# Transformer layer with mixture of experts on one core: loads, constants and first products placed anew

## The chip, the core and the metric

The kernel runs on one core of one Trainium2 chip. The metric is the device time of one execution in microseconds (us), as the median of several runs; lower is better. The engines are TensorE (PE), VectorE (DVE), ScalarE (ACT), GpSimd (POOL, here called Pool) and SyncE (SP), which issues most transfers. Each engine takes its own instructions strictly in the order written, and waits on counting semaphores.

## The reference

```python
x = L0_attn_x                                   # (8, 1024, 256) float32
xn = _layernorm(x, axis=-1)
x = x + _L0_attn_ref(xn, w_qkv, w_o) + _L0_ffn_ref(xn, rw1, rb1, rw2, rb2, ew1, eb1, ew2, eb2)
# attention: 16 heads of 16, causal softmax of q.k / sqrt(256), times v, times w_o
# ffn: logits = relu(xn @ rw1 + rb1) @ rw2 + rb2; top 2 of 8 experts, softmax of the two;
#      each expert takes its first 1024 tokens; h = relu(token @ ew1 + eb1); h @ ew2 + eb2,
#      weighted and summed back at the token's place
```

## The kernel before

The 8192 tokens go in 16 blocks of 512 (phase 1, `NB` = 16), then attention and experts go in 32 units of one batch element and four heads each (phase 2, `U` = 32). Float32 products are made of three passes with high and low parts (`mm3`, `pass3`).

**Phase 1, block n.** VectorE takes the statistics of x (`statistics`), Pool raises the variance to the power -1/2 (`inverse_deviation`), VectorE normalises into xn (`normalize`). TensorE transposes xn (`transposes`); ScalarE copies the high part out (`high`), VectorE subtracts the low part (`low`). TensorE then runs, in this order: eight groups of six products of rw1 (m = 0 to 7), whose results ScalarE sends through bias and relu; the transposes of block n+1; two groups for v; the products with rw2, which VectorE copies to `ltp`; the first q/k tile; the sum of the logit parts (line 1451), which waits for that copy; three more q/k tiles. The results use a ring of four banks, so each group waits until its bank's last content has been read. Group 4 of a block thus waits for the relu of group 0.

VectorE's order within block n is: two remainders of block n-1 (`rest`), the expert weights (`weights`), the normalisation of block n+1, the places in the experts' lists (`positions`), the low parts, the statistics of block n+2, the copy `ltp`, remainder 0, the choice of the experts (`choice`). Pool makes the third part of each q/k tile (`third`) and scatters the block's rows to the experts' buffer (`scatter`).

SyncE's program of phase 1 is the loop at the end of the function `_(sp)`: `loads` (x of block n+2, and in every other block a copy of x to the output), then `stores` (v and the parts of the four q/k tiles, each when its third part is done). After block 3 it loads the stacked parts of k and q of batch 0, groups 0 and 1 (`load_stack`, six transfers of 128 KB each, four calls), the first expert's weight and v of group 0.

**Products for the maxima.** The softmax needs an upper bound per query, so each unit first has 48 score products (`s1_chunk`, STEP1) whose maxima VectorE takes (`reduce`). Those of unit u+1 run in unit u. Those of unit 0 and the first of unit 1 run in phase 1: `EARLY` names the blocks that take six each (two at group 4, two behind v, two behind the rw2 products). `AHEAD` is by how many unit 1's are ahead. The first of them waits for both stacks of group 0 (`qk_ready[0]`, 12 transfers).

**Phase 2.** A unit has 48 slots: a score product (`s2_chunk`), which ScalarE turns into exps, a product for the maxima of the next unit, the products with v (`av_step`), and slices of the expert work that `plan` deals out. The expert work of a chunk is T (transposes of its rows), H0 to H3 (first layer), S0 and S1 (second layer, whose results VectorE reads into `eo`). `FIRST` is the written order of these parts for units 0 to 3. Parts use two banks in turn.

**The start.** Pool sets small constants, then its `fill` tile, the low part of w_qkv, that of w_o, zeros in wth and wtl and a pattern of ones in the four `ks` tiles (line 710). The bias rows are transposed on TensorE after all four small loads have landed. VectorE subtracts the low part of rw1 in one instruction.

## Time and profile before

| | |
|---|---|
| three runs | 1789.29, 1790.37, 1792.35 us, median 1790.37 |
| profiled execution | 1794.62 us, its span 1792.9 us |
| TensorE busy | 1718.9 us, 96% of the span |
| VectorE, ScalarE, Pool busy | 77%, 65%, 46% |
| mean granted TensorE clock | 0.987 of full speed |
| transfers | 197.29 MB, mean 110 GB/s |

### The profile page before, as it was taken

What the parts mean: (1) busy time and instruction counts of PE and PEld (TensorE: products, weight loads), DVE (VectorE), ACT (ScalarE), POOL (GpSimd) and SP (SyncE); (2) the same over time, 40 slices, a digit from 0 to 9 for tenths busy, and PEclk for the clock granted to TensorE, in tenths of its full rate; (3) what the DMA queues carried; (4) which work ended last, traced back from release to release, by engine and by line L of the source; (5) the groups of instructions that cost most, each with busy time, mean ns of one, the idle gap of its engine ahead of it and who ended that gap; (6) DMA issues with size and microseconds to landing.
All of it is one profiled execution on the core that took longest, in us unless ns stands there. A gap on an engine that the chain in (4) does not pass through costs nothing.

```text
span 1792.9 us, 35718 instructions
## 1 busy us (share of the span) xinstructions
PE 1718.9 (96%) x12077; PEld 1097.6 (61%) x12077; DVE 1382.1 (77%) x4052; ACT 1158.1 (65%) x2425; POOL 824.3 (46%) x822
## 2 busy tenths in 40 slices
PE   6995999998899999999999999999999999999998
PEld 5774777775456566556655655565565556555655
DVE  6664787776678788888888888888888888888882
ACT  4552544444766777677677667776777777677666
POOL 5552555554533543453354334443543443444334
PEclk9997999998999999999999999999999999999999
DMA  9666655444344545454544545453556444454412
GB/s 326 220 165 192 191 172 157 153 150 126 81 89 74 101 81 106 70 104 87 89 93 75 102 72 91 84 103 72 101 81 110 73 100 96 78 93 75 79 37 51
DMA packets 159255, 197.29 MB, mean 110 GB/s; under 512 B 26699, under 2 KB 134227, under 8 KB 158944
## 3 DMA queue, kind: packets, MB, share of 16 engines
q1 hardware_dynamic: 135392, 173.68, 42.1%
q0 software_dynamic: 23680, 21.33, 7.8%
q8 instruction: 96, 1.57, 0.4%
q14 instruction: 87, 0.71, 0.1%
HBM read 113.32 MB, written 93.91 MB: 116 GB/s over the span
## 4 chain that ended last, share of the span: by engine, by line
PE 83%; DVE 6%; ACT 3%; issue 3%; DMA 3%; SPq 2%; POOL 1%; DVEq 0%; ACTq 0%; POOLq 0%
PE bank L1330 20%; PE bank L1466 15%; PE bank L1487 15%; PE bank L1364 13%; PE bank L1334 5%; PE bank L1335 5%; PE bank L1336 5%; DVE bank L1166 2%; DMA xb<-in_L_attn_x_dram 1%; PE bank L1430 1%; SPq L493 1%; DMA xd<-disp 1%; ACT pt L923 1%; PE bank L1451 1%; PE bank L1343 1%
## 5 line engine op out<-in xcount | busy, mean ns | idle before, releaser
L923 ACT ACTIVATE pt<-bank 128x512 f32<-128x512 f32 (+3 forms) x1536 | 747.1, 494 | 391.5 <-PE bank L1466 365.6
L1166 DVE CUSTOM_DVE_ANT_0 bank<-bank,causal 128x128 f32<-128x128 f32 (+3 forms) x1024 | 502.9, 498 | 190.6 <-PE bank L1364 175.0
L1466 PE MATMUL bank<-qs,ks 98*128 98x512 bf16 (+3 forms) x1536 | 519.2, 338 | 11.6 <-ACT pt L923 7.1
L1364 PE MATMUL bank<-ks,qs 96*128 96x512 bf16 (+3 forms) x1536 | 502.6, 330 | 14.7 <-DVE mxB L1169 6.4
L1169 DVE TENSOR_REDUCE mxB<-bank 128x1 f32<-128x512 f32 x512 | 347.9, 688 | 46.4 <-PE bank L1364 39.1
L1466 PEld LDWEIGHTS bank<-qs,ks 98*128 98x128 bf16 x1536 | 148.5, 97 | 307.7 <-ACT pt L923 215.5
L745 POOL TENSOR_SCALAR_AFFINE_SELECT pt<-pt 128x512 f32<-128x512 f32 x256 | 169.0, 660 | 359.3 <-ACT pt L923 358.3
L1487 PE MATMUL bank<-pt,vh 128*32 128x512 f32 (+3 forms) x3072 | 329.7, 501 | 0.6 <-POOL pt L745 0.6
L767 POOL TENSOR_TENSOR hl<-hf,hh 128x512 fp32r<-128x512 f32 x128 | 164.0, 1281 | 128.7 <-ACT hh L965 128.7
L1364 PEld LDWEIGHTS bank<-ks,qs 96*128 96x128 bf16 x1536 | 149.9, 99 | 51.7 <-DVE mxA L1166 13.4
L1330 PE MATMUL bank<-w2h,hl 128*128 128x256 f32 x512 | 178.1, 348 | 0.0
L1330 PE MATMUL bank<-dTh,w1h 128*128 128x256 f32 x512 | 171.3, 335 | 0.0
L1330 PE MATMUL bank<-w2h,hh 128*128 128x256 f32 x512 | 168.3, 329 | 2.0 <-DVE eo L1280 2.0
L1330 PE MATMUL bank<-w2l,hh 128*128 128x256 f32 x512 | 167.7, 327 | 0.0
L1330 PE MATMUL bank<-dTh,w1l 128*128 128x256 f32 x512 | 156.8, 306 | 0.0
L1330 PE MATMUL bank<-dTl,w1h 128*128 128x256 f32 x512 | 156.1, 305 | 0.0
L775 POOL DMA_INDIRECT out_dram<-eo,tok x64 | 101.8, 1591 | 105.7 <-issue 94.4
L1487 PEld LDWEIGHTS bank<-pt,vh 128*32 128x32 f32 x3072 | 60.6, 108 | 113.6 <-issue 78.1
L878 ACT ACTIVATE hT<-bank,biasT 128x512 f32<-128x512 f32 x128 | 84.6, 686 | 57.2 <-PE bank L1336 54.2
L1330 PEld LDWEIGHTS bank<-w2h,hh 128*128 128x128 f32 x512 | 97.8, 191 | 18.2 <-DVE eo L1280 2.5
L894 ACT ACTIVATE qst<-bank 128x512 bf16<-128x512 f32 x64 | 37.9, 593 | 110.0 <-PE bank L1336 110.0
L1330 PEld LDWEIGHTS bank<-w2h,hl 128*128 128x128 f32 x512 | 98.2, 192 | 16.8 <-issue 0.4
(172 smaller groups left out, 3164.7 us busy)
## 6 DMA issues: line engine op xcount, KB each, us to landing
qk_parts<-qst SPq DMA_DIRECT2D x64, 384.0 KB, 2.6
ks<-qk_parts SPq DMA_DIRECT2D x192, 128.0 KB, 4.4
qs<-qk_parts SPq DMA_DIRECT2D x192, 128.0 KB, 7.1
v_ones<-vst SPq DMA_DIRECT2D x64, 256.0 KB
wstage<-in_L_ffn_ew_dram SPq DMA_DIRECT2D x16, 1024.0 KB, 7.7
vh<-v_ones SPq DMA_DIRECT2D x32, 512.0 KB, 3.7
disp<-fill SPq DMA_DIRECT2D x8, 1088.0 KB, 11.8
xd<-disp SPq DMA_DIRECT2D x32, 272.0 KB, 8.3
```

Source lines behind the costliest of these rows:

```text
L745: nc.gpsimd.affine_select(out=pt[s % 2][:, :, 0:P], in_=pt[s % 2][:, :, 0:P], compare_op=ALU.is_ge, fill=0.0, base=0, pattern=[[0, HG], [1 ...
L767: nc.gpsimd.tensor_tensor(hl[:, 2 * r:2 * r + 2, :], hf[r % 2][:, :, :], hh[:, 2 * r:2 * r + 2, :].bitcast(F32), ALU.subtract).then_inc(h_ ...
L775: nc.gpsimd.indirect_dma_start(out=outf, out_offset=bass.IndirectOffsetOnAxis(ap=tok[u % 2][:, r:r + 1], axis=0), in_=eo[r][:, :], in_offs ...
L923: nc.scalar.activation(pt[s % 2][:, j, 0:nq], bS2[j % 2][:, 0:nq], ACT.Exp, scale=RS).then_inc(exp_done, 1)
L1166: nc.vector.tensor_tensor_reduce(bank, bank, causal[:, 512 - nk:512], 1.0, LOWEST, ALU.add, ALU.max, accum_out=dst).then_inc(s1_max, 1)
L1169: nc.vector.tensor_reduce(dst, bank, AX, ALU.max).then_inc(s1_max, 1)
L1330: return mm(dst, a, b, start=(first and t == 0), stop=(last and t == 2))
L1334: mm(dst, ah, bh, start=first, stop=False)
L1335: mm(dst, ah, bl, start=False, stop=False)
L1364: o = mm(bank[:, 0:nk], qs[g][0:KR, qt // 4, j, P * (qt % 4):P * (qt % 4 + 1)], ks[g][0:KR, kc, j, 0:nk], start=True, stop=True)
L1466: o = mm(bank[:, 0:nq], ks[g][0:KR + MROWS, kt // 4, j, P * (kt % 4):P * (kt % 4 + 1)], qs[g][0:KR + MROWS, c, j, q0 - 512 * c:512], start ...
L1487: o = mm(bAV[c][32 * j:32 * j + 32, q0 - 512 * c:512], vh[g % 2][:, kt, j, :], pt[s % 2][:, j, 0:nq], start=(kt == 0), stop=True, tile_pos ...
```

## The change

It has these parts:

- SyncE loads one stack of six transfers after each of blocks 3 (ks of group 0), 4 (qs of group 0), 7 (ks of group 1) and 8 (qs of group 1); the first expert's weight and v go after block 6.
- Pool's constants are split: after the normalisation of block 1 come w_o's low part, wth, wtl and ks 0 and 1; after block 0's third parts come ks 2 and 3 and the wait for the filled buffer.
- `EARLY` begins with block 5, so that phase 1 holds 66 products for the maxima and `AHEAD` is 18.
- The bias transpose waits for its own two loads; rw1's low part is made in two halves; TensorE gets 13 and 5 products with no use (`keep_clock`).
- In `FIRST`, T of the next chunk stands ahead of S0 for the first three chunks.
- At the last block VectorE takes remainders 2 and 3 inside the choice; ScalarE takes the last second parts and the last small exp inside unit 0; TensorE starts unit 0 when remainder 1 is read, places come at slot 2; the transpose of the maxima in block 14 comes behind the first q/k tile.

```diff
+        LAYERS = ["H0", "H1", "H2", "H3"]
+        FIRST = [(c, k) for c in range(3) for k in LAYERS + ["T", "S0", "S1"]]
+        FIRST += [(3, k) for k in LAYERS + ["S0", "T", "S1"]]
...
-        EARLY = list(range(6, 16))
+        EARLY = list(range(5, 16))
...
-                    for g in range(2):
-                        load_stack(ks[g], 1, TERMS_K, 0, g, qk_ready[g])
-                        load_stack(qs[g], 0, TERMS_Q, 0, g, qk_ready[g])
-                    sp.wait_ge(rw1_lo, 1)
+                if n in (3, 7):
+                    load_stack(ks[n // 4], 1, TERMS_K, 0, n // 4, qk_ready[n // 4])
+                if n in (4, 8):
+                    load_stack(qs[n // 8], 0, TERMS_Q, 0, n // 8, qk_ready[n // 8])
+                if n == 6:
+                    sp.wait_ge(rw1_lo, 2)
                     load_w1(0)
                     load_v(0, 0, 0)
...
+            pool.wait_ge(ln_done, 3)
+            def constants(i):
+                if i == 0:
+                    pool.wait_ge(wo_hi, 1)
+                    nc.gpsimd.tensor_tensor(wol[:, :, :], wos[:, :, :], woh[:, :, :].bitcast(F32), ALU.subtract)
+                    nc.gpsimd.memset(wth[:, :].bitcast(F32), 0.0)
+                    nc.gpsimd.memset(wtl[:, :].bitcast(F32), 0.0)
+                for k in range(2):
+                    o = nc.gpsimd.memset(ks[2 * i + k][:, :, :, :].bitcast(F32), ONES2)
+                if i:
+                    o.then_inc(k_ones, 1)
+            constants(0)
...
                 for k in range(4):
                     third(n, k)
+                if n == 0:
+                    constants(1)
+                    pool.wait_ge(s_fill, 16 * E)
...
+                    if u == 0 and slot in (0, 1):
+                        second(NB - 1, 2 + slot)
+                    if u == 0 and slot == 1:
+                        gap_exp(NB - 1)
...
                         rest(n, 1)
+                        if n == NB - 1:
+                            rest(n, 2)
+                            rest(n, 3)
...
-                    if u == 0 and slot == 1:
+                    if u == 0 and slot == 2:
                         weights(NB - 1)
...
+            def keep_clock(times):
+                for _ in range(times):
+                    mm(bR[:, :], onesb[:, :], causal[:, :], start=True, stop=True)
             pe.wait_ge(c_pool, 2)
+            keep_clock(13)
             transposes(0, 0)
-            pe.wait_ge(s_load, 16 * 4)
+            pe.wait_ge(s_bias, 16 * 2)
             nc.tensor.transpose(bL[:, 0:9 * MH], brow[:, :], ident[0:9 * MH, 0:9 * MH]).then_inc(c_bias, 1)
+            keep_clock(5)
...
                     qk_tile(0)
+                    if n == NB - 2:
+                        pe.wait_ge(lo_done, 2 * n + 4)
+                        pe.wait_ge(s1_max, APART + 2 + early_chunks(n, 2)[1] + 1)
+                        nc.tensor.transpose(bAV[0][0:16, 0:P], mxA[0][:, :, :].rearrange("p j t -> p (j t)"), ident[:, :]
+                                            ).then_inc(mt_ready, 1)
...
-            pe.wait_ge(g_act, (NB + 2) * GA)
-            pe.wait_ge(g_dve, (NB + 2) * GD)
+            done, v = g_value(NB - 1, 11)
+            pe.wait_ge(done, v)
...
-                    if u == 0 and slot == 0:
+                    if u == 0 and slot == 2:
                         places(NB - 1)
```

## Rows read from the trace of the kernel before

**Rows 1.** Page, busy time, share and instructions of each engine.
```profile
PE 1718.9 (96%) x12077; PEld 1097.6 (61%) x12077; DVE 1382.1 (77%) x4052; ACT 1158.1 (65%) x2425; POOL 824.3 (46%) x822
```
**Rows 2.** Windows: stretch, length, busy per engine, granted clock, transfer share, GB/s.
```profile
30.40:34.50 4.10, 4.10 (x24) 4.10 (x23) 2.77 (x9) 1.68 (x3) 0.00 (x0) 0.58 1.13 351
...
132.80:154.90 22.10, 0.00 (x1) 0.00 (x0) 2.52 (x11) 0.60 (x1) 1.60 (x3) 0.58 1.04 261
...
156.00:160.00 4.00, 4.00 (x13) 3.32 (x13) 1.14 (x6) 0.28 (x1) 0.00 (x0) 0.50 0.23 69
...
436.00:450.00 14.00, 11.50 (x55) 3.06 (x53) 9.74 (x40) 6.06 (x13) 7.57 (x9) 0.52 0.63 154
```
**Rows 3.** Chain of waits, the transposes in blocks 2, 3, 5, 14: start, us, what.
```profile
78.52 0.87 PE bank L1343 x8
...
102.07 0.87 PE bank L1343 x8
...
174.06 0.87 PE bank L1343 x8
...
395.01 0.87 PE bank L1343 x8
```
**Rows 4.** Timeline of the start: start, us, engine, line, what, idle before.
```profile
9.52 1.94 PE L1343 MATMUL bank<-ident,xn 128*128 128x128 f32 x8 [9.52 <-DVE xn L1056]
...
13.57 0.38 PE L1380 MATMUL bank<-ident,brow 72*128 72x72 f32 x1 [2.11 <-DMA rw2p<-in_L_ffn_rw_dram]
...
18.81 1.85 ACT L878 ACTIVATE hT<-bank,biasT 128x512 f32<-128x512 f32 x3 [2.95 <-DVE xn L1079]
...
19.77 9.85 DVE L1056 TENSOR_SCALAR xn<-xb,mv,rstd 128x256 f32<-128x256 f32 x4 [1.05 <-POOL rstd L684]
...
21.46 7.05 POOL L710 MEMSET ks<- 128x2048 f32 x4
...
29.68 1.23 PE L1343 MATMUL bank<-ident,xn 128*128 128x128 f32 x8 [3.34 <-DVE xn L1056]
```
**Rows 5.** Timeline of Pool, VectorE and SyncE around the seam of blocks 3 and 4.
```profile
117.48 2.32 POOL L720 TENSOR_TENSOR qst<-res,qst 128x512 bf16<-128x512 f32 x2 [2.36 <-ACT qst L901]
...
120.40 1.38 DVE L1056 TENSOR_SCALAR xn<-xb,mv,rstd 128x256 f32<-128x256 f32 x4
...
120.44 2.80 SPq L493 DMA_DIRECT2D ks<-qk_parts  x6
...
133.31 0.49 SPq L472 DMA_DIRECT2D xb<-in_L_attn_x_dram  x1
...
152.20 1.40 DVE L1040 BATCH_NORM_STATS2 stats<-xb 128x6 f32<-128x256 f32 x4 [23.75 <-DMA xb<-in_L_attn_x_dram]
```
**Rows 6.** Timeline of TensorE and VectorE at the beginning of unit 0.
```profile
435.88 0.38 PE L1466 MATMUL bank<-qs,ks 98*128 98x512 bf16 x1 [3.25 <-ACTq L914]
...
443.43 2.82 DVE L1169 TENSOR_REDUCE mxB<-bank 128x1 f32<-128x512 f32 x4
```
**Rows 7.** DMA view, the first two stacks after block 3: KB each, us to landing.
```profile
ks<-qk_parts SPq DMA_DIRECT2D x6, 128.0 KB, 4.9
...
qs<-qk_parts SPq DMA_DIRECT2D x6, 128.0 KB, 8.1
```
**Rows 8.** Timeline of Pool, VectorE and TensorE in block 8.
```profile
238.75 2.30 POOL L720 TENSOR_TENSOR qst<-res,qst 128x512 bf16<-128x512 f32 x2 [2.36 <-ACT qst L901]
...
250.10 1.40 DVE L1040 BATCH_NORM_STATS2 stats<-xb 128x6 f32<-128x256 f32 x4
...
253.49 0.69 DVE L1211 COPY ltp<-bank 128x512 f32<-128x512 f32 x1
...
255.30 0.95 PE L1451 MATMUL bank<-sum,ltp 128*128 128x8 f32 x8
```
**Rows 9.** Timeline of TensorE in block 14.
```profile
402.43 0.27 PE L1437 MATMUL bank<-ident,mxA 128*16 128x128 f32 x1 [1.36 <-DVE mxA L1166]
```
**Rows 10.** Waits of TensorE from 480 to 700 us: total, times, longest.
```profile
PE bank L1330 <- DVE eo L1280: 2.0, 2, 1.2
```

More of the change, by code:

```diff
@@ L173, in layer_kernel @@
         s_load = sem("small_loads")
+        s_bias = sem("bias_rows_loaded")
         s_rw1 = sem("rw1_loaded")
@@ L280, in layer_kernel @@
         WO_AT = [["W0"], ["W1", "W2"], ["W3"], []]
-        FIRST = [(c, k) for c in range(4) for k in ("H0", "H1", "H2", "H3", "S0", "T", "S1")]
+        LAYERS = ["H0", "H1", "H2", "H3"]
+        FIRST = [(c, k) for c in range(3) for k in LAYERS + ["T", "S0", "S1"]]
+        FIRST += [(3, k) for k in LAYERS + ["S0", "T", "S1"]]
         FIRST = [(0, "T")] + [(c + 1, k) if k == "T" else (c, k) for c, k in FIRST]
@@ L703, in _ @@
             inverse_deviation(1)
-            pool.wait_ge(wo_hi, 1)
-            nc.gpsimd.tensor_tensor(wol[:, :, :], wos[:, :, :], woh[:, :, :].bitcast(F32), ALU.subtract)
-            nc.gpsimd.memset(wth[:, :].bitcast(F32), 0.0)
-            nc.gpsimd.memset(wtl[:, :].bitcast(F32), 0.0)
-            for i in range(4):
-                o = nc.gpsimd.memset(ks[i][:, :, :, :].bitcast(F32), ONES2)
-            o.then_inc(k_ones, 1)
-            pool.wait_ge(s_fill, 16 * E)
+            pool.wait_ge(ln_done, 3)
[10 more added lines that the diff above has]
+            constants(0)
             def settled():
@@ L847, in _ @@
             act.sem_inc(g_act, 2 * GA)
+            act.sem_inc(exp_done, 2)
             def high_w(e, i, ld, hi_sem, wh):
@@ L872, in _, with second, gap_exp @@
             act.wait_ge(c_rest, 1)
+            def second(n, k):
+                s, v = g_value(n, 10 + k)
+                act.wait_ge(s, v)
+                nc.scalar.activation(qst[k][:, 1, :], res[k][:, :], ACT.Copy).then_inc(b2_done, 1)
+            def gap_exp(n):
+                act.wait_ge(gap_ready, n + 1)
+                nc.scalar.activation(one["egap"][:, :], one["gap"][:, :], ACT.Exp).then_inc(e_done, 1)
             for i in range(NB // PB):
@@ L895, in first @@
                                              ).then_inc(b1_done, 1)
-                    def second(k):
-                        s, v = g_value(n, 10 + k)
-                        act.wait_ge(s, v)
-                        nc.scalar.activation(qst[k][:, 1, :], res[k][:, :], ACT.Copy).then_inc(b2_done, 1)
                     first(0)
                     first(1)
-                    second(0)
-                    second(1)
+                    second(n, 0)
+                    second(n, 1)
                     first(2)
                     first(3)
-                    act.wait_ge(gap_ready, n + 1)
-                    nc.scalar.activation(one["egap"][:, :], one["gap"][:, :], ACT.Exp).then_inc(e_done, 1)
-                    second(2)
-                    second(3)
-            act.sem_inc(exp_done, 2)
+                    if n < NB - 1:
+                        gap_exp(n)
+                        second(n, 2)
+                        second(n, 3)
             RS = 1.0 / float(C) ** 0.5
@@ L1067, in _, with low_rw1 @@
             dve.wait_ge(rw1_hi, 1)
-            nc.vector.tensor_tensor(rw1l[:, :, :], stage[:, :, :], rw1h[:, :, :].bitcast(F32), ALU.subtract
-                                    ).then_inc(rw1_lo, 1)
+            def low_rw1(half):
+                q = slice(H // 2 * half, H // 2 * (half + 1))
+                nc.vector.tensor_tensor(rw1l[:, :, q], stage[:, :, q], rw1h[:, :, q].bitcast(F32), ALU.subtract
+                                        ).then_inc(rw1_lo, 1)
+            low_rw1(0)
             for k in range(KC):
                 low(k, 0, 0)
-            dve.wait_ge(s_load, 16 * 4)
             dve.wait_ge(c_bias, 1)
             nc.vector.tensor_copy(biasT[:, :], bL[:, 0:9 * MH]).then_inc(c_bias, 1)
+            low_rw1(1)
             statistics(1, 1, 1)
+            dve.wait_ge(s_load, 16 * 2)
             nc.vector.memset(vst[:, :, :, :], 1.0)
@@ L1395, in _ @@
                         if m == 4:
+                            pe.wait_ge(rw1_lo, 2)
                             if n == NB - 1:
@@ L1427, in _ @@
                     pe.wait_ge(lt_done, n + 1)
+                    pe.wait_ge(s_load, 16 * 2)
                     for r in range(2):
@@ L1433, in _ @@
                     early(n, 2)
-                    if n == NB - 2:
-                        pe.wait_ge(lo_done, 2 * n + 4)
-                        pe.wait_ge(s1_max, APART + 2 + early_chunks(n, 2)[1] + 1)
-                        nc.tensor.transpose(bAV[0][0:16, 0:P], mxA[0][:, :, :].rearrange("p j t -> p (j t)"), ident[:, :]
-                                            ).then_inc(mt_ready, 1)
                     def qk_tile(k):
@@ L1463, in s2_chunk @@
                 nq = 512 * (c + 1) - q0
+                if u == 0 and s == 0 and j < 2:
+                    done, v = g_value(NB - 1, 12 + j)
+                    pe.wait_ge(done, v)
                 pe.wait_ge(exp_done, 48 * u + 4 * s + j + 1)
```

7 lines of the change are left out of this document (3 added, 4 removed).

## The prediction

> **What bounds the kernel now.** I read the page first: TensorE is busy 96% of the span [rows 1], so time can only come from stretches in which it stands or runs at the lower clock. The windows view gives these [rows 2]. In steady blocks of phase 1 TensorE is full: the transposes of the next block recur every 102.07 - 78.52 = 23.55 us, and every (395.01 - 174.06) / 9 = 24.55 us once six products for the maxima are in a block [rows 3]. Three places break this.
>
> (1) The start. The normalisation of block 1 lasts 9.85 us; in block 3 it lasts 1.38 us [rows 4, 5]. It ends when Pool's constants end (memsets of ks, 21.46 to 28.51) [rows 4]. TensorE waits 3.34 us for it and then runs some 3.4 us at 1.2 GHz (granted 0.58 over 4.1 us) [rows 2, 4].
>
> (2) Block 4. From block 3 to block 5 the transposes are 174.06 - 102.07 = 71.99 us apart where two periods are 47.10: a loss of 24.9 us [rows 3]. TensorE stands 22.1 us and then runs for 5 us at 1.2 GHz [rows 2]. The statistics of block 6 waited 23.75 us for its x, whose load was issued at 133.31 behind 24 stack loads, an expert weight and v. The copy of the logits stands behind the statistics on VectorE, and TensorE waits for that copy [rows 5].
>
> (3) The seam to unit 0. TensorE waits 3.25 us [rows 6], then shows 0.52 from 436 to 450 us [rows 2].
>
> **The change part by part.**
>
> *Start.* Filler products from 4.5 us on let TensorE come to the first transposes at 2.4 GHz: 0.87 us [rows 3] in place of 1.94 [rows 4]. Thirteen fillers of 512 columns cost 13 x 0.43 = 5.5 us at 1.2 GHz, so at worst they end at 10.0, half a microsecond late; with the rise on the way, in time. The bias transpose no longer waits 2.1 us for rw2 [rows 4], and the halved rw1 subtraction frees VectorE for the x split 1.1 us earlier. The first group (m=0) should start near 12.3 in place of 13.7. But group 4 needs group 0's bank, hence the first relu, which waits for VectorE's memsets and began at 18.81 [rows 4]; VectorE's work ahead of it is only reordered, so I gain 0.5 there: 18.3 + 0.7 for the relu + 4 groups x 6 x 0.2275 = 24.5 for the end of group 7. The normalisation, with Pool now waiting for it, takes 1.4 us from 19 and is ready. So the transposes begin at 24.5 and not 29.68: 5.2 us; the slow stretch behind them goes, 3.4 us at half speed: 1.7. Sum 7 us, between 5 (first relu no earlier, some slow clock left) and 8.
>
> The moved constants: wol, two small memsets and ks 0 and 1 (about 5.3 us) run while VectorE reads PSUM; nobody waits for wol or k_ones before block 3. Ks 2 and 3 (3.5 us) come behind block 0's third parts and meet the normalisation of block 2, which starts 0.6 us after those third parts (120.40 against 119.80) and would end 4.6 us after them; the transposes come 5.8 us after them (125.62, a period after 102.07) [rows 3, 5]. Covered by about 1 us; uncovered it costs up to 2. The scatter of block 0 slips by 3.5 us beside TensorE.
> On that meeting: the row shows VectorE held across all of Pool's instructions in a row, 19.77 to past 28.5, not just one [rows 4]. The Trainium skill, SBUF — State Buffer, section Who interferes with whom, has the port pair locked for one instruction, the loser blocked until it ends; by that the normalisation would wait one memset (1.8 us), by the row both. Either stays under the 5.8 us, so the sum is the same; a third memset there would part them.
>
> *Divided loads, block 4.* With only the six ks loads (issued 120.44 to 123.24) ahead, x of block 6 is issued near 123.3. The four groups of six landed with medians 4.9 and 8.1 us after issue for the first two [rows 7], i.e. around 126.6 and 132.7: one group takes 6 us, so the first is through at 129 to 129.6, and x (512 KB) follows in 1.5: 131. To be free it must land by 129.9: statistics 2.1 and copy 0.7 must end by 132.8, when TensorE is there. Late by 1.2 (0 to 2).
>
> *Products in block 5.* The first product of block 5 (after group 3) waits for all twelve transfers of group 0. The qs six are issued after the stores of block 4, which end with Pool's last third part. In block 3 that ends at 119.80 [rows 5]; TensorE reaches that point 0.2 us later (125.62 less four groups of 1.365). The six are issued in the next 3.4 us. The ks six were all landed 9.3 us after that point (129.1 to 129.6) [rows 5, 7]; if the last one, issued at 3.0, took no longer than the median 4.9, it would be 7.9. TensorE's queue is in order and nothing passes the wait, so it stands 8.5 us (7.7 to 9.1) in block 5, and runs slowly behind it for 3.4 to 5 us: 2 us more. VectorE's reduce, the next statistics and ScalarE's relu of group 4 stand with it.
> So place 2 gives 24.9 - 1.2 - 8.5 - 2.0 = 13.2 us.
>
> *Divided loads, blocks 6 to 8.* The weight and v (1.5 MB) go ahead of x of block 9, issued 1.7 us after the stores; landed by about 9.7, just in time. The ks six of group 1 (behind block 7) and the qs six (behind block 8) each put x at 11.3 us after the last third part. In block 8 now that part ends at 241.05, statistics start at 250.10, and the copy ends at 254.1 against TensorE's 255.30 [rows 8]: free up to 10.2. Two times 1.1: 2 us lost (0 to 4).
>
> *Eleven early blocks.* Six more products in phase 1: a period grows by 24.55 - 23.55 = 1.0 [rows 3]; the added ones are wide, 1.1 us lost. Unit 0 loses six reduces of 0.7 us (2.82 us for four) [rows 6]; see below.
>
> *Transpose behind the first q/k tile.* The 1.36 us gap of block 14 [rows 9] is filled; VectorE starts the choice later relative to TensorE, so 1.0 (0 to 1.4).
>
> *Seam and unit 0.* TensorE may start scores after two remainders instead of the end of the choice, 3 us earlier, but the choice itself now ends at about 437.0 (two remainders of 0.65 inside it, waiting for ScalarE), so the first reduce of unit 0 starts no earlier than now, and the third score, places and second product wait for it: TensorE gets a gap of 2.8 us two slots later. The first slots have narrow chunks instead of four wide ones, and slots 30 to 35 have none (about 0.9 us a slot down to ScalarE's 0.6). I take 3 us: 0 if the latency between engines stays the limit, 6 if the clock also stays up (14 us at 0.52 now [rows 2]).
>
> *T ahead of S.* S1 no longer waits for VectorE's read of S0: TensorE's 2.0 us of such waits in units 1 to 3 [rows 10] shrink by 1.5 (0 to 2). Unit 2 gives 20 passes to unit 3 (104 and 148); at full TensorE the sum is equal.
>
> **Sum.** 7.0 + 13.2 - 2.0 - 1.1 + 1.0 + 3.0 + 1.5 = 22.6 us. The profiled execution took 1794.6 us (span 1792.9), 4.3 above the median of the runs, 1790.4; the places are stalls, the same in both, so 1790.4 - 22.6 = 1768.
>
> **Rivals.**
> A. Block 5 doesn't stand: the transfers land as TensorE arrives. Then 10.5 us more is gained: 1757.5. For it: a store and six transfers on a quiet queue might go faster than those of the heap. Against: the issue alone lasts 3.4 us past TensorE's arrival. Chance 0.12.
> B. The lesser parts don't pay: unit 0 gives nothing, x is late by 2 us in blocks 4, 8 and 9, and the memsets delay block 2's transposes: 3 + 3 + 2 = 8 lost, 1776. Chance 0.2.
> C. The normalisation wasn't held by Pool: then the start gives 2 us, not 7, 1773. Only the coincidence of the ends speaks for Pool, with 1.38 against 9.85. Chance 0.04.
> D. Slower than before: the wait in block 5 leaves TensorE at 1.2 GHz. A block of 23.55 us of dense products costs as much again at half speed, so 22.6 us are given back once the low clock lasts one whole block; at one and a half 1803. Against: after 22.1 us of standing the clock was back after 5 us of dense work [rows 2]. Chance 0.03.
> E. My forecast, 1768, with its own range 1763 to 1773: 0.61.
>
> Faster by over 0.2% (3.6 us, about what a measurement of this kernel tells from no change) holds in all but D and a sliver of B: 0.95; same 0.02; slower 0.03. The range takes in A and B: 1757 to 1777.
>
> **What will show it.** Right: normalisation of block 1 near 1.4 us and transposes near 24.5; in block 4 a wait of about 1 us; in block 5 TensorE idle 7 to 9 us, released by a transfer of qs; 0.5 to 2 us waits for x in blocks 8 and 9; unit 0 some 2 to 4 us shorter. Wrong: no idle time in block 5, low clock beyond 5 us after it, or a new wait in units 1 to 3.

## The result, and the profile after

The changed kernel takes 1777.13 us (median of four runs, 1774.22 to 1780.04) against 1790.75 (1789.29 to 1792.35) beside it: a ratio of 0.9924, 95% interval 0.9905 to 0.9942, 13.6 us faster. The forecast was 1768 with a range from 1757 to 1777, so the median lies just above the range. The direction was right, the forecast gain too large by 9 us. The profiled execution took 1777.46 us (span 1775.7); against the 1794.62 of before that is 17.2 us, where the sum of the prediction was 22.6.

TensorE's page line, as in [rows 1], and the windows that answer to [rows 2] (stretch, length, busy per engine, granted clock, transfer share, GB/s):

```profile
PE 1721.0 (97%) x12095; PEld 1096.7 (62%) x12095; DVE 1377.7 (78%) x4053; ACT 1155.8 (65%) x2425; POOL 823.5 (46%) x822
...
30.00:34.00 4.00, 4.00 (x31) 2.58 (x21) 1.74 (x7) 0.68 (x2) 1.01 (x1) 1.00 1.13 351
...
144.00:148.00 4.00, 0.05 (x1) 0.08 (x2) 0.00 (x0) 0.00 (x0) 3.09 (x4) 0.50 1.02 150
148.00:156.00 8.00, 8.00 (x25) 6.38 (x26) 0.61 (x4) 2.06 (x3) 4.17 (x5) 0.64 0.31 105
...
424.00:428.00 4.00, 1.21 (x4) 0.30 (x5) 3.69 (x22) 1.25 (x3) 0.64 (x1) 0.50 0.24 82
428.00:432.00 4.00, 4.00 (x15) 0.86 (x14) 1.56 (x4) 0.88 (x2) 3.23 (x4) 0.50 1.03 228
```

The slow stretch behind the start is gone. In place of 22.1 us without work in block 4 there is a shorter one in block 5, and the slow clock at the beginning of unit 0 is still there.

The start and the first blocks, timeline (start, us, engine, line, what, idle before in brackets), to be read beside [rows 4]:

```profile
10.09 1.20 PE L1375 MATMUL bank<-ident,xn 128*128 128x128 f32 x8
...
19.17 3.17 ACT L905 ACTIVATE hT<-bank,biasT 128x512 f32<-128x512 f32 x5 [3.42 <-issue]
...
20.14 1.38 DVE L1080 TENSOR_SCALAR xn<-xb,mv,rstd 128x256 f32<-128x256 f32 x4 [1.06 <-POOL rstd L689]
...
25.55 1.03 PE L1375 MATMUL bank<-ident,xn 128*128 128x128 f32 x8
...
43.80 3.13 DVE L1165 CAST xn<-tokf 128x4 uint32<-128x4 f32 x1
...
61.51 3.05 DVE L1150 TENSOR_TENSOR m<-oh 128x32 bf16<-128x32 f32 x1
...
62.22 2.29 POOL L731 TENSOR_TENSOR qst<-res,qst 128x512 bf16<-128x512 f32 x2
```

The normalisation of block 1 lasts 1.38 us and the transposes start at 25.55 and not 29.68. The first relu (19.17) is later than before (18.81); but the first x landed later in this execution too (VectorE's first statistics start at 5.14 against 4.60), and counted from there the relu comes 0.2 us earlier. The lines at 43.80 and 61.51 show the two moved memsets: a CAST of four numbers per partition lasts 3.13 us beside them, which costs nothing there, and the scatter that they delay pushes Pool's third part onto the instruction `m`, for which TensorE does wait (0.44 us, 64.62).

Blocks 5, 8 and 9, beside [rows 5, 8], and the beginning of unit 0, beside [rows 6]:

```profile
139.22 3.01 SPq L496 DMA_DIRECT2D qs<-qk_parts  x6
...
147.95 0.37 PE L1396 MATMUL bank<-ks,qs 96*128 96x128 bf16 x2 [8.79 <-issue]
...
235.37 1.41 DVE L1064 BATCH_NORM_STATS2 stats<-xb 128x6 f32<-128x256 f32 x4 [1.85 <-DMA xb<-in_L_attn_x_dram]
...
261.01 1.41 DVE L1064 BATCH_NORM_STATS2 stats<-xb 128x6 f32<-128x256 f32 x4 [1.40 <-DMA xb<-in_L_attn_x_dram]
...
420.66 1.06 DVE L1150 TENSOR_TENSOR m<-oh 128x32 bf16<-128x32 f32 x1
421.72 1.28 DVE L1203 TENSOR_REDUCE mxB<-bank 128x1 f32<-128x512 f32 x2
...
422.45 0.23 PE L1396 MATMUL bank<-ks,qs 96*128 96x128 bf16 x1 [2.05 <-DVE mxB L1203]
...
440.58 4.98 POOL L750 TENSOR_TENSOR w1l<-wstage,w1h 128x512 fp32r<-128x512 f32 x4
...
445.84 0.43 SPq L512 DMA_DIRECT2D wstage<-in_L_ffn_ew_dram  x1
...
454.89 0.63 ACT L867 ACTIVATE w2h<-wstage 128x512 fp32r<-128x512 f32 x1 [0.34 <-DMA wstage<-in_L_ffn_ew_dram]
```

The 17.2 us by place: how much earlier than before a landmark comes, from the starts of the transposes of a block and of the transpose of the maxima in a unit.

| landmark | before | after | earlier by | step |
|---|---|---|---|---|
| transposes in block 1 (of block 2) | 54.80 | 49.10 | 5.7 | +5.7 |
| transposes in block 2 | 78.36 | 73.63 | 4.7 | -1.0 |
| transposes in block 5 | 173.90 | 156.31 | 17.6 | +12.9 |
| transposes in block 14 | 394.86 | 380.65 | 14.2 | -3.4 |
| maxima in unit 0 | 437.48 | 419.92 | 17.6 | +3.4 |
| maxima in unit 1 | 484.15 | 467.88 | 16.3 | -1.3 |
| maxima in unit 5 | 657.71 | 640.42 | 17.3 | +1.0 |
| end of the span | 1792.9 | 1775.7 | 17.2 | -0.1 |

### The profile page after: what moved, and what is told of

Read it like the earlier page. It is cut to its first block, busy times and chain, and to the rows that moved or that the text cites. A ratio compares the mean times of both kernels' runs of the same rounds, so it can differ in the third digit from the quotient of the medians.

```text
span 1775.7 us, 35787 instructions
## 1 busy us (share of the span) xinstructions
PE 1721.0 (97%) x12095; PEld 1096.7 (62%) x12095; DVE 1377.7 (78%) x4053; ACT 1155.8 (65%) x2425; POOL 823.5 (46%) x822
## 4 chain that ended last, share of the span: by engine, by line
PE 81%; DVE 5%; DMA 4%; issue 3%; ACT 3%; SPq 2%; POOL 1%; DVEq 0%; ACTq 0%; POOLq 0%
PE bank L1362 20%; PE bank L1509 15%; PE bank L1530 14%; PE bank L1396 13%; PE bank L1366 5%; PE bank L1368 5%; PE bank L1367 5%; DMA xd<-disp 2%; DVE bank L1200 2%; PE bank L1471 1%; SPq L496 1%; DMA xb<-in_L_attn_x_dram 1%; ACT pt L943 1%; DMA attc<-att 1%; PE bank L1491 1%
## 5 line engine op out<-in xcount | busy, mean ns | idle before, releaser
L1362 PEld LDWEIGHTS bank<-w2h,hl 128*128 128x128 f32 x512 | 98.3, 192 | 17.1 <-issue 0.4
L731 POOL TENSOR_TENSOR qst<-res,qst 128x512 bf16<-128x512 f32 x64 | 73.4, 1169 | 73.3 <-ACT qst L893 73.3
## 6 DMA issues: line engine op xcount, KB each, us to landing
disp<-fill SPq DMA_DIRECT2D x8, 1088.0 KB, 12.2
```

The source lines that it names most:

```text
L1362: return mm(dst, a, b, start=(first and t == 0), stop=(last and t == 2))
```

## The experiments

Each kernel ran four to ten times beside the kernel before, in five groups. The median of the kernel before in the groups was 1794.48 (after_again, early6, oldloads, xahead), 1793.31 (constbefore, constahead, seamold, unit0fill), 1793.98 (rw1whole, noclock, xahead_const, xahead_const_fill), 1793.33 (firstold, all_halves, all_halves_fill, before_again) and 1792.75 us (the last two). The ratio is to the kernel before of the same group. The changed kernel, called after below, ran in the first group only (1778.46) and with the result (1777.13); beside a kernel of another group it is compared across groups.

| kernel | median, us | ratio, 95% interval |
|---|---|---|
| after_again | 1778.46 | 0.9906, 0.9894 to 0.9919 |
| early6 | 1768.13 | 0.9852, 0.9838 to 0.9866 |
| oldloads | 1787.9 | 0.9968, 0.9956 to 0.9979 |
| xahead | 1763.6 | 0.9829, 0.9817 to 0.9842 |
| constbefore | 1779.94 | 0.9929, 0.9915 to 0.9942 |
| constahead | 1777.37 | 0.9910, 0.9897 to 0.9924 |
| seamold | 1775.81 | 0.9905, 0.9890 to 0.9920 |
| unit0fill | 1775.26 | 0.9897, 0.9882 to 0.9912 |
| rw1whole | 1775.01 | 0.9890, 0.9875 to 0.9905 |
| noclock | 1779.21 | 0.9913, 0.9899 to 0.9926 |
| xahead_const | 1761.48 | 0.9816, 0.9802 to 0.9829 |
| xahead_const_fill | 1761.55 | 0.9818, 0.9805 to 0.9832 |
| firstold | 1776.47 | 0.9902, 0.9888 to 0.9916 |
| all_halves | 1763.23 | 0.9834, 0.9821 to 0.9847 |
| all_halves_fill | 1761.49 | 0.9823, 0.9810 to 0.9837 |
| before_again | 1793.8 | 1.0006, 0.9995 to 1.0016 |
| x3ahead | 1760.32 | 0.9819, 0.9805 to 0.9833 |
| x3ahead_seamold | 1761.0 | 0.9825, 0.9812 to 0.9839 |

### The base of the sum

**after_again** is the changed kernel once more.

> The changed kernel as it is, as the base for the others on this chip. Profiled executions of before and after are 17.2 us apart, the medians of four runs each 13.6. Theory P (the profile's sum holds, the four runs scattered): about 17 us below before. Theory M (the profiled execution of before was a slow one by some 3.5 us, in its start or its transfers): 13 to 14 us below before, with the profile of this run again near 1776 to 1778.

It is 16.0 us under the kernel before of its group, and its profile (span 1776.7) is 1.0 from the first one.

**before_again** is the kernel before.

> The kernel before once more, to see where its profiled execution (1794.6 us) and the median of its first three runs (1790.4) part. If the 4 us are in the stall of block 4 (22.1 us) or in unit 0, this trace shows another length there at another total; if this trace has the same landmarks to 0.3 us and again lasts 1794, then the first runs were of a chip on which the kernel before is faster, and the profile is the better base for a sum.

Its profiled execution took 1792.36 us. It comes 0.6 us later out of the start, has made them good by block 7 (transposes at 222.57 in both), since after a wait for x the start no longer counts, and reaches the end of phase 1 at the same time (394.85 against 394.86). Then unit 0 takes 44.63 us and not 46.67. The window is:

```profile
464.00:468.00 4.00, 3.80 (x26) 1.01 (x19) 3.15 (x11) 2.16 (x4) 0.00 (x0) 1.00 0.46 140
```

In the first profile TensorE was at 0.57 in that stretch:

```profile
464.00:468.00 4.00, 3.96 (x15) 0.80 (x14) 2.08 (x6) 1.31 (x3) 0.00 (x0) 0.57 0.68 222
```

So of the 2.3 us between the two spans 2.0 are in unit 0, and none in the stall of block 4. Over the 64 runs of the kernel before in the five groups the time goes with the clock: 17 with a mean granted clock of 0.990 average 1791.5 us, 19 with 0.988 average 1794.7. The 1790.4 from which I subtracted was the median of three, and lower than each of the five medians since, which lie nearer to the profile's 1794.6. The groups ran on several chips, whose averages for this kernel lie between 1792.3 and 1794.4, while single runs on one of them go from 1789.7 to 1797.6; whether the low median was chance or another chip stays open.

### The wait in block 5 and the divided loads

**early6**: the products for the maxima begin in block 6.

```diff
-        EARLY = list(range(5, 16))
+        EARLY = list(range(6, 16))
```

> The changed kernel with EARLY from block 6 again (60 products in phase 1, 12 ahead). Theory W (the wait of block 5 for the qs stack is a plain loss of 8.8 us, and 2 us of low clock behind it): 10 to 11 us faster than the changed kernel, some 1766 us, no TensorE idle time over 1 us between 120 and 150 us; unit 0 no longer than now by more than 1 us. Rival (the wait covers work that would be late anyway, as x of block 7 or the scatter; the six products then stand in unit 0): gain under 5 us.

Confirmed: 1768.1, 10.3 under after in its group. Transposes in block 5 at 144.35 in place of 156.31, 12.0 us earlier; at the maxima of unit 0 it is 10.0 (409.90 against 419.92). In early6's profile unit 0 takes 49.20 us, 1.2 more than in after's first profile and 0.5 less than in its second (49.71). The six early products of block 5 were thus bought at 10 us, the largest single loss of the change.

**oldloads**: all 24 stack loads, the weight and v behind block 3, the rest as in after.

> The changed kernel with all four stacks, the expert weight and v loaded after block 3, as before. Theory L (undivided loads cost the 22 us wait and 2.7 us of low clock of block 4, dividing them costs 10.8 in block 5 and 2 to 3 in blocks 8 and 9): slower than the changed kernel by 24.9 - 10.8 - 2.5 = 11.6 us, about 1789; x of block 6 waits over 20 us, block 5 doesn't wait. Rival (dividing only moved the backlog): within 4 us of the changed kernel.

9.4 us slower than after, where 11.6 were expected. VectorE and TensorE again stand for x(6) (timeline and window):

```profile
146.19 1.41 DVE L1062 BATCH_NORM_STATS2 stats<-xb 128x6 f32<-128x256 f32 x4 [22.96 <-DMA xb<-in_L_attn_x_dram]
...
128.00:150.00 22.00, 1.02 (x5) 1.03 (x6) 3.15 (x11) 0.28 (x1) 2.01 (x2) 0.59 1.05 273
```

and block 5 does not stand. At the transposes in block 5 oldloads is 12.5 us behind after (168.81 against 156.31), in block 14 still 9.3 (389.95 against 380.65): dividing the loads takes the wait of 22 us away, gives 8.8 back in block 5 and 3.2 more in blocks 6 to 14.

**xahead**: in blocks 4, 7, 8 and 9 the load of x is issued ahead of what was put behind the stores, and qs of group 0 comes right behind ks, after block 3.

```diff
+                if n + 1 in X_AHEAD:
+                    next_x(n + 1)
...
-                if n in (4, 8):
+                if n in (3, 8):
                     load_stack(qs[n // 8], 0, TERMS_Q, 0, n // 8, qk_ready[n // 8])
```

> The changed kernel with x of blocks 6, 9, 10 and 11 loaded ahead of the stacks or weights behind which it stands, and both stacks of group 0 after block 3; EARLY from block 5 stays. Theory Q (all that is lost in blocks 4 to 9 is queueing: x behind stacks, qs issued too late): no wait over 0.5 us in blocks 4, 5, 8 and 9; gain 10.8 in block 5 and 2 to 3 in blocks 8 and 9, 13 us, about 1764. Rival (the wider products of early blocks 8 to 10, on VectorE, are what makes those periods 26 us): gain 10.8 only, and the periods of blocks 9 and 10 stay near 26.

1763.6, 14.9 under after. Timeline and windows of it:

```profile
115.09 0.53 SPq L476 DMA_DIRECT2D xb<-in_L_attn_x_dram  x1
115.86 2.82 SPq L497 DMA_DIRECT2D ks<-qk_parts  x6
118.73 2.77 SPq L497 DMA_DIRECT2D qs<-qk_parts  x6
...
120.00:144.00 24.00, 24.00 (x147) 19.03 (x146) 16.91 (x56) 12.33 (x21) 13.86 (x14) 1.00 0.96 258
144.00:168.00 24.00, 24.00 (x150) 19.03 (x149) 18.28 (x64) 12.33 (x21) 13.55 (x13) 1.00 0.46 142
```

x goes first and takes no harm, the twelve stacks land a block before they are read, and TensorE is full through 48 us. The prediction treated the order within SyncE's queue as given; with it turned round there is nothing to wait for in blocks 4, 5, 8 or 9. The transposes in block 5 are 12.2 us earlier than in after (144.12), and from there to block 14 it takes 221.29 us in place of 224.34. The first part is the wait for qs, now issued a block earlier, and the slow clock behind it; only the second, 3.1 us, is that of x standing ahead of the stacks in blocks 8 and 9. What both stacks after block 3 would cost without x ahead of them was not run.

### The start

**constbefore**: all constants ahead of the normalisation, as before.

> The changed kernel with all of Pool's constants where they were, ahead of the normalisation of block 1. Theory N (Pool's constants hold the normalisation): it ends near 29.5 us again, transposes of block 1 at 29.7 in place of 25.3, low clock behind them 1.7 us, and the collision behind block 0 (1.0) is gone: 5 us slower, some 1783. Rival (the start is set by the first relu and the transfers): under 2 us slower, normalisation 1.4 us long.

The normalisation lasts as long as before, with the same four memsets beside it (timeline):

```profile
19.80 9.85 DVE L1078 TENSOR_SCALAR xn<-xb,mv,rstd 128x256 f32<-128x256 f32 x4 [1.05 <-POOL rstd L689]
...
21.49 7.05 POOL L718 MEMSET ks<- 128x2048 f32 x4
```

That Pool holds VectorE (against rival C) is shown. The transposes in block 14 are 3.6 us later than in after (384.24 against 380.65); the median is 1.5 to 2.8 later, where 5 were expected.

**constahead**: all four ks memsets behind the normalisation of block 1.

> The changed kernel with ks 2 and 3 set right behind ks 0 and 1, after the normalisation of block 1, and none behind block 0. Theory P (the 3.5 us of memsets behind block 0 push the scatter of block 0 and with it Pool's third parts of block 1 onto VectorE's choice, whose two-input instruction took 3.05 us): the transposes of blocks 1 and 2 are 23.55 us apart again in place of 24.5, gain 1.0 us. Rival (the late load of x of block 3, 1.3 us, makes that period long): no gain, the period stays over 24.2.

The transposes in blocks 1 and 2 are 23.58 us apart in place of 24.53, and `m` is short again: the microsecond is the memsets' behind block 0. At the end, 1777.37, it can't be told from after (unit 0 took 51.3 us in its profile).

**rw1whole**: rw1's low part in one instruction.

> After, with the low part of rw1 made in one instruction on VectorE, ahead of the low parts of block 0. Theory: in after the second half stands behind the low parts and ahead of the memsets and statistics, so that halving frees the low parts early but relu 0 waits for the same work; made whole, the low parts start about 1.1 us later and relu 0 at the same time, 19.2: transposes of block 1 at 25.3 to 25.6, time within 1 us of after, 1777. Rival (the prediction's): halving is worth 0.5 to 1.1 us of the start: transposes at 26.1 to 26.7, 1778.

My expectation had a false step: the low parts of block 0 don't start later, as they wait for ScalarE's copy anyway (0.90 us in after). VectorE is through with everything ahead of relu 0 sooner, as its queue (timeline) is the whole part, low, statistics, memsets without the second half in between:

```profile
9.50 2.28 DVE L1096 TENSOR_TENSOR rw1l<-stage,rw1h 128x2048 fp32r<-128x2048 f32 x1
11.70 1.28 DVE L1086 TENSOR_TENSOR xTl<-bank,xTh 128x512 fp32r<-128x512 f32 x2
...
18.11 3.19 ACT L905 ACTIVATE hT<-bank,biasT 128x512 f32<-128x512 f32 x5 [2.91 <-DVE xn L1109]
...
24.49 1.03 PE L1374 MATMUL bank<-ident,xn 128*128 128x128 f32 x8
```

Relu 0 at 18.1 and the transposes at 24.5 are the two times of the prediction, reached by undoing one of its edits. (0.3 of the 1.06 us is an earlier x(0), 4.81 against 5.14.) The halving cost 0.7 of the start. In block 3 the lead is 0.8 (72.81 against 73.63), and in block 14 the transposes come at 379.13, level with after_again (379.19); the median, 1775.0, is 2.1 to 3.5 us under after's two, so what it owes to the start these traces don't show.

**noclock**: without the 13 and 5 products of no use.

> After without the 13 and 5 fillers at the start. Prediction's terms: the first transposes take 1.94 in place of 1.20 and the first groups run at the lower clock; the first groups are narrow in time, 3 groups of 1.365 at half speed give 4.1 us, but TensorE waits for relu 0 ahead of group 4 (0.9 us in after), which covers that much: 2 to 3 us slower, transposes of block 1 at 27.5 to 28.5, 1779.5. Rival: the first relu is late by VectorE's work, and TensorE's slow stretch is covered by that wait and the bias transpose: transposes no later than 26.2, 1777.5.

The first transposes take 1.94 us and start at 9.73, the next come at 27.01, 1.5 us later than in after with an x(0) 0.3 us earlier: the fillers are worth 1.5 to 1.8 us at the start. At the end it is 0.7 to 2.1 us slower than after's two medians, within the intervals.

**x3ahead**: xahead_const (below) and rw1whole, with the load of x(3) ahead of block 0's stores.

```diff
-                if n not in X_AHEAD:
+                if n not in X_AHEAD + (1,):
                     next_x(n)
+                if n == 0:
+                    next_x(1)
```

> xahead_const with rw1's low part whole and the load of x of block 3 issued ahead of block 0's stores. In the kernel with both earlier repairs, SyncE issued this load at 47.0 us, behind the stores of block 0, and it landed at 53.2 whether the start was early (transposes of block 1 at 24.12) or late (25.23): TensorE waited 0.9 us for the copy behind the statistics in the early case, and the microsecond was gone by block 3 (72.39 against 72.50). Theory: issued near 33 us, x(3) is there in time and the 1.1 us stay: transposes of block 5 near 118.5 in place of 119.6, 1760.4. Rival: Pool holds VectorE at another place in block 1 or 2, or unit 0 gives the microsecond back: landmarks or end as in xahead_const, 1761.5.

1760.3, the best median of all. The load is issued at 33.23 in place of 47, and the four periods from block 0 to block 4 are 23.55 us each (24.78 to 118.99). Without this edit the transposes in block 4 come at 119.50 from a start at 24.12 (all_halves, below) and at 119.61 from one at 25.23 (xahead_const): an earlier start was lost at x(3) until this load moved. The 1.2 us on xahead_const lie within the intervals; that the landmark is kept is shown.

### Unit 0, the seam and T

**seamold**: remainders, second parts, weights, places and TensorE's wait at the seam as before.

> The changed kernel with the seam to unit 0 as before: remainders 2 and 3 behind the choice, last second parts and small exp in phase 1, TensorE waiting for all reads, places at slot 0, weights at slot 1. Theory S (the seam edits start unit 0's products earlier but end the choice later, so they carry 1 to 2 us): 1 to 2 us slower. Rival (they carry nothing, since unit 0 then runs longer at the low clock): within 0.7 us. Rival 2 (they cost): faster by 1 or more.

1775.8, where 1 to 2 us more than after were expected. From the transposes in block 14 to the maxima of unit 0 it takes 42.5 us, 3.2 more than after (39.3), and unit 0 is then the shortest of the variants (45.1 us). The seam edits bring nothing that the end shows.

**x3ahead_seamold** is the same edit on x3ahead.

> x3ahead with the seam between block 15 and unit 0 as in the kernel before (remainders 2 and 3 behind the choice, ScalarE's last second parts in phase 1, TensorE's wait for all of phase 1). Theory: the seam edits carry nothing measurable (seamold alone 0.9905 against 0.9906 and 0.9924): same as x3ahead within 1 us, with the start of unit 0 some 2 us later and unit 0 shorter by as much. Rival: they cost about 1.5 us, as the trace of seamold shows the shortest unit 0 of all (45.1 us): 1759. Other rival: in a kernel without the other stalls they pay: 1762.5.

1761.0 against 1760.3: the same, without the other stalls too.

**unit0fill**: a product of 512 columns with no use in each of the first 36 slots of unit 0.

> The changed kernel with one more product of 512 columns without use in each of slots 0 to 35 of unit 0 (36 in all, 7.8 us of TensorE at 2.4 GHz), into the bank that the logits used. Theory K (the six products moved out of unit 0 and the waits at its start leave TensorE at 1.2 GHz in unit 0, which is what eats their gain): the granted clock stays near 1.00 from 430 us on, and unit 0 gets shorter by 2 to 5 us. Rival V (VectorE's and ScalarE's latency sets unit 0, clock or not): the clock rises and the time stays within 1 us. Rival C (the fillers stand in the way of the chain): 2 to 8 us slower.

1775.3, within the intervals of after. TensorE is at 2.4 GHz through nearly all of the first half and unit 0 still takes 50.2 us. ScalarE and TensorE then stand for the expert's second weight (windows and timeline):

```profile
424.00:448.00 24.00, 21.29 (x123) 6.85 (x123) 20.04 (x55) 13.47 (x29) 14.82 (x15) 0.98 0.72 128
...
453.43 0.63 ACT L867 ACTIVATE w2h<-wstage 128x512 fp32r<-128x512 f32 x1 [2.29 <-DMA wstage<-in_L_ffn_ew_dram]
...
454.60 0.39 PE L1509 MATMUL bank<-qs,ks 98*128 98x512 bf16 x1 [2.79 <-ACT pt L943]
```

**xahead_const** puts xahead and constahead together; **xahead_const_fill** adds fillers over 40 slots of unit 0.

> xahead with the ks 2 and 3 memsets put straight behind those of ks 0 and 1. Theory: the two repairs touch different places, so their gains add: xahead measured 1763.6, the memset edit alone moved the period of block 1 to 2 from 24.53 back to 23.58, which is 1.0 us; expected 1762.6, transposes after block 8 all 1.0 earlier than in xahead. Rival: as in the memset edit alone (1777.37 against 1778.46 and 1777.13), the microsecond is lost again where unit 0 runs at the lower clock: 1763.6, with the block landmarks 1.0 earlier and unit 0 longer by as much.

> xahead_const with 50 products of no use in unit 0 (one of 512 columns in each of slots 0 to 29, two in slots 30 to 39). Theory w2: with the fillers TensorE stays at 2.4 GHz, but the second half of unit 0 is bounded by the load of the expert's second weight, which SyncE issues when Pool has made the low part of the first; ScalarE waits for it at slot 32 (2.29 us in unit0fill) and unit 0 stays near 50 us: 0 to 2 us better than xahead_const, 1760.5 to 1762.6. Rival clock: the low clock was the bound in unit 0, and with more fillers over the second half the stage gets near the 45 us of the seam variant: 4 to 5 us better, 1757.5. Rival cost: 50 x 0.21 = 10.7 us of products on TensorE add to unit 0, which then is longer by 2 or more: 1764.5.

1761.48, a ratio of 0.9816 against 0.9829 of xahead: the intervals touch, and its landmarks are 0.9 us earlier (403.74 against 404.66 in unit 0), so the memsets' microsecond adds up. With fillers it is 1761.55, though the clock differs plainly (440 to 444 us, without and with them):

```profile
440.00:444.00 4.00, 3.74 (x16) 1.41 (x16) 0.73 (x2) 3.49 (x8) 3.92 (x4) 0.50 0.00 0
```
```profile
440.00:444.00 4.00, 4.00 (x29) 1.76 (x31) 0.56 (x1) 3.70 (x9) 3.93 (x5) 1.00 0.00 0
```

In the two profiles unit 0 takes 49.33 us without and 48.16 with them, and the ends of the spans are 0.2 us apart (1759.8 and 1759.6). So a clock raised by fillers brings nothing at the end. The fillers take TensorE some 10.7 us themselves (an estimate, 50 x 0.21); what the higher clock would bring without them is not shown.

**all_halves** and **all_halves_fill**: rw1whole besides, and the second weight in two loads, the first when two low parts of the first weight are done.

```diff
-                    sp.wait_ge(w1_split, 4)
-                    load_w2(0)
+                    sp.wait_ge(w1_split, 2)
+                    half_w2(0, w2_ld)
+                    sp.wait_ge(w1_split, 4)
+                    half_w2(1, w2_half)
```

> xahead_const with rw1's low part whole and the second expert weight of batch 0 loaded in two halves, the first as soon as two of the four low parts of the first weight are done (2.5 us earlier). rw1whole measured 0.0016 to 0.0034 of the ratio under after, with its transposes of block 1 1.06 us earlier, of which 0.3 is an earlier x(0): 0.7 us expected. Theory w2: ScalarE waited 1.2 us for this weight in xahead_const and TensorE stood there and then ran slowly for some 5 us; without that wait 1.3 + 2 us: 1761.5 - 0.7 - 3.3 = 1757.5. Rival: TensorE's waits for VectorE's maxima at slots 15 to 28 take its place and the clock is low anyway: 1761.5 - 0.7 = 1760.8.

> all_halves with the 50 products of no use in unit 0. Theory w2: the clock is up and the wait of 1.2 us for the weight is gone: unit 0 takes 47.0 instead of the 48.2 of xahead_const_fill, 1761.5 - 0.7 - 1.3 = 1759.5. Rival: as with xahead_const_fill, what unit 0 gains is not seen at the end: 1760.8.

Both expectations failed, and the edit did not do what it says: SyncE issued both halves at 429.6 to 430.1, as it had stood until 428.11 for the scattered rows of the last block, which it loads first. Unit 0 took 50.4 and 49.8 us. The trace shows one place where its front came to be a microsecond later (timeline of VectorE, first xahead_const, then all_halves; Pool's instructions beside it start at 404.34 and 404.31, in both 1.13 us ahead of `gap`):

```profile
404.48 1.06 DVE L1158 TENSOR_TENSOR m<-oh 128x32 bf16<-128x32 f32 x1
405.47 0.15 DVE L1160 TENSOR_TENSOR gap<-top 128x4 f32<-128x4 f32 x1
```
```profile
404.45 1.07 DVE L1167 TENSOR_TENSOR m<-oh 128x32 bf16<-128x32 f32 x1
405.44 1.16 DVE L1169 TENSOR_TENSOR gap<-top 128x4 f32<-128x4 f32 x1
```

This microsecond is not what makes unit 0 long: `gap` lasted 1.16 us in x3ahead and oldloads too, where unit 0 took 47.6 and 47.4 us, and 0.15 in after_again, where it took 49.7. Among the sixteen profiles with the seam of after (fillers included) it takes 46.8 to 50.2 us with `gap` short and 47.4 to 51.3 with it long. What makes the rest of the spread is open.

**firstold**: S0 ahead of T in all four chunks, as before.

> After with the written order of the expert parts as before (S0, T, S1 in all four chunks). Theory: T ahead of S took 2.0 us of waits for the copies into eo out of units 1 to 3, but units 1 to 3 together last 130.3 to 131.3 us in all kernels with the new order and 130.98 in the kernel before, so the waits were not what sets the end: within 0.7 us of after, 1777 to 1778.5. Rival (the prediction's): the waits were on the path, 1.5 to 2 us slower, 1779.5, with units 1 to 3 at 132.5.

1776.5, the same as after. From the maxima of unit 1 to those of unit 5 it takes 173.2 us (469.13 to 642.36), in after 172.5 (467.88 to 640.42), in before 173.6. That would make T ahead worth 0.7 us, but after_again, the same kernel as after, takes 173.5 (468.20 to 641.71). Over all profiles the seventeen with T ahead average 172.9 and the three without 173.5: some 0.6 us, less than two profiles of one kernel differ by. The waits of [rows 10] are there again (TensorE from 462 to 645 us: total, times, longest), and in after they are not:

```profile
PE bank L1361 <- DVE eo L1311: 2.0, 2, 1.2
```

## Why the prediction was wrong

What failed first of all are the terms behind block 14: the transpose, the seam and unit 0, and T ahead of S. They were put at 5.5 us. From the transposes in block 14 to the end of the span the first profiles of the two kernels differ by 3.0 us (1398.0 and 1395.1), and the second ones, before_again and after_again, by 1.8 us the other way (1395.8 and 1397.5). Up to block 14 17.1 us were forecast and 14.2 and 15.7 found: there the mechanisms were right and some sizes were off. Point by point, in the prediction's own steps; what is found is from the first profiles where nothing else is said, and adds up to 17.0 of their 17.2 us.

*Start: 7.0 forecast, 4.7 found (5.7 in the second profiles).* That Pool held the normalisation was right, and so was its new length. The two mis-sized terms: relu 0 was to come 0.5 earlier; it came 0.4 later. Of these 0.9 us, 0.5 are the later landing of the first x in this execution (5.14 against 4.60), which is chance: in before_again the first statistics start at 5.22. The rest belongs to the halved instruction. It was to free VectorE for the low parts 1.1 us earlier, but already in before VectorE waited there for ScalarE's copy (timeline):

```profile
12.13 1.29 DVE L1062 TENSOR_TENSOR xTl<-bank,xTh 128x512 fp32r<-128x512 f32 x2 [0.23 <-ACT xTh L858]
```

In after it waits 0.90 us there, and the second half then stands ahead of relu 0; made whole, relu 0 comes 0.7 earlier, counted from the first x (rw1whole). And the cover of the two memsets was looked for at one place, the normalisation of block 2, where it held (47.17, 1.38 us). It was missing at the next: the scatter "slips by 3.5 us beside TensorE", I wrote, but behind the scatter Pool's next third part slipped onto `m`, for which TensorE waits. The bound named there, 2 us uncovered, holds the 1.0 that it cost.

On the same meeting the prediction weighed the row against the Trainium skill (SBUF — State Buffer, section Who interferes with whom). The row decides again: the CAST lasted 3.13 us across both memsets, not to the end of one. By the Trainium skill, in the same section, VectorE contends with a Pool instruction that reads SBUF when both its own inputs are in SBUF, and issue order decides who blocks. The trace agrees for `m`: with two such inputs and begun at 61.51, behind Pool's power instruction of 61.18, it lasted 3.05 us. Why `gap` lasted 0.15 in one kernel and 1.16 in another the starts don't show, as its distance to Pool's is the same in both.

*Blocks 4 and 5: 13.2 forecast, 13.9 found.* (The step of 12.9 in the table holds the 1.0 us of block 5's six products too, which the prediction has in its next term.) x(6) was late by 1.50 us, with no wait of TensorE behind it, so the 1.2 of the sum was not lost. TensorE stood 8.79 us where 8.5 were worked out. The transposes in blocks 4 and 5 are 35.57 us apart (120.74 to 156.31); less 24.55 for a period and 8.79 this leaves 2.2 for the slow clock, against 2.0. The low clock itself lasted 5.8 us (0.64 over 148 to 156), beyond the 5 that the prediction had named as a sign of being wrong; it cost 0.2 us more than forecast. early6 prices wait and slow clock at 10.3 at the end, 10.5 in the prediction. Rival A is out.

*Blocks 6 to 8 and the early products: -3.1 forecast, -4.4 found.* x was late by 1.85 and 1.40 us in blocks 8 and 9. By xahead, which has these waits no more, they cost 3.1 where 2.0 were forecast; the rest is 1.0 in block 5 and 0.3 in the blocks behind, against 1.1.

*Transpose behind the q/k tile, seam and unit 0: 4.0 forecast, 2.1 found in the first profiles, -2.2 in the second.* From the transposes in block 14 to the maxima of unit 1 before takes 89.29 us and after 87.23, but before_again 86.84 and after_again 89.01. The 1.36 us gap of [rows 9] is gone (388.70, no idle before), but seamold, which keeps that edit, goes from block 14 to unit 0 in 42.5 us as before did (42.6): filled, the gap is worth 0.1 there, and the 3.4 us gained on this stretch are the seam's. This is the step that failed in its reasoning. I named the latency between engines and the clock as what could limit unit 0, and took 3 us between 0 and 6. Fillers that raise the clock bring nothing at the end (xahead_const_fill). What TensorE waits for in after's unit 0 is VectorE's maxima, 7.7 us in seven waits, and ScalarE's exps, 2.9 us. In the second half the load of the second weight, which waits behind the scattered rows and Pool's low parts, adds to it in some kernels: 0.34 us of waiting in after, 2.29 in unit0fill, none in all_halves. What the seam gains at the front is given back there, and seamold with less ends at the same time. Whether VectorE's chain or that load is the floor of unit 0 stays open, as all_halves did not move the load.

*T ahead of S: 1.5 forecast, 0.7 found in the first two profiles, some 0.6 over all.* The waits for `eo` (2.0 us) went, but most of them were no time on the path.

*The base.* Subtracting a sum made from a profile of 1794.6 us from a median of 1790.4 took for granted that the 4.2 us are in nothing that the change touches. Of the 2.3 us between the two profiles of before 2.0 are in unit 0, which the change touches; where the rest of the 4.2 lies no trace shows. The base itself was met again beside the result (1790.75); but the stalls of that one profile were not those of the runs: the two kernels differ by 13.6 and 16.0 us between medians of one group, by 17.2 between the first profiles and by 13.9 between the second (1792.36 and 1778.46). With the sum as it was, the profile's base would have given 1772, and the five medians of 1792.8 to 1794.5 about 1771. Rival B (1776, chance 0.2) named two of the lesser losses, unit 0 and the memsets; its time is the nearest, in part by luck, as the further delays of x that it put at 3 us did not come (3.1 in all, where the forecast already had 3.2).

## What to carry to other kernels

Where one queue issues both small urgent loads and large later ones, look at the order first: with x ahead and the two stacks side by side a block before they are read, the kernel gained another 14.9 us, nearly as much as the whole change (16.0 in the same group). Some 12 of them are the stack issued in time, 3 the x ahead. When a Pool instruction is moved, follow Pool's queue to the next place where VectorE meets it, not only to the first. And make the sum and its base from the same execution; read in a second profile of each kernel where its runs part, before taking a stall as constant or crediting an edit with a microsecond or two.

## What the runs showed of the hardware

VectorE, beside Pool, was held across several of its instructions in a row: 9.85 us for the four instructions of a normalisation beside seven of Pool's (1.38 without), 3.13 beside two memsets, 3.05 beside Pool's power instruction and two third parts. In unit 0 `den` took 2.47 us beside the last two low parts of the weight (xahead_const, 426.55), and 0.42 in other units. But `gap`, which comes when one Pool instruction ends and the next begins, slipped in between them (0.15 us) in nine of the sixteen profiles with the seam of after, and was held (1.16 us) in the other seven. At the other end, 50 added products of 512 columns in unit 0 moved the clock from 0.50 to 1.00 in one stretch of it (440 to 444 us) and the median by nothing (1761.48 and 1761.55).
